# The first slots of a fused recurrent and ternary layer: another order of x tiles and weights on VectorE

### What is the reference?

```python
def reference(x, W_zf, b_zf, W_hf, b_hf, W_zs, b_zs, W_hs, b_hs, W_g, b_g, weight):   # x: 2 x 8192 x 512, float32
    def attn(x):
        z = sigmoid(x @ W_z + b_z)                # W_z = [W_zf, W_zs], W_h = [W_hf, W_hs]: 512 x 512
        h = scan(1 - z, z * (x @ W_h + b_h))      # h[t] = (1 - z[t]) * h[t-1] + z[t] * h~[t]
        return sigmoid(h @ W_g + b_g) * h
    def ffn(x):                                   # Hadamard transform, 4-bit activations, ternary weights
        xq = quantize(x @ H)
        return xq @ ternary(weight).T
    x = x + layernorm(attn(layernorm(x)))
    return x + layernorm(ffn(layernorm(x)))
```

### What does the change do?

- VectorE runs the negative slots in an order of their own (`first_slot`): statistics of the x tiles run two tiles ahead of the slot's own tile, instead of one, until tile 3, and tiles 4 and 5 are taken in slot -1.
- ScalarE squares the z weights in slot -5 instead of -4 and the h weights in -4 instead of -3; the high halves are written block by block (four 128x512 blocks), one slot later for the h weights and for the z weights.
- VectorE signals each scaled block, and writes the low half block by block. The z low half stands in slot -2 (before: -1); the h scaling stands in slot -1 (before: -2); the h low half stands first in slot 0's weight work.
- The second load of x (tiles 4 to 7) is issued in slot -3 instead of slot -5; the later loads of the ring follow two slots later each, except the last.

```diff
--- before.py
+++ after.py
@@ -318,10 +318,11 @@
 
                 if s == FIRST:
                     load(0, 0)
+                if s == -3:
                     sp.wait_ge(got_h, 32)
                     load(0, 1)
-                if s in range(-3, 7, 2) or s == 9:
-                    step, c = (1 + (s + 3) // 4, (s + 3) % 4 // 2) if s < 7 else (held - 1, B - 1)
+                if s in range(-1, 11, 2):
+                    step, c = 1 + (s + 1) // 4, (s + 1) % 4 // 2
                     if (step, c) == (1, 0):
                         sp.wait_ge(got_g, 16)
                     if (step, c) == (held - 1, B - 1):
@@ -451,18 +452,20 @@
                 nc.scalar.activation(sq, raw, ACT.Square).then_inc(squares, 1)
 
             def hi_half(n, raw, hi):
-                act.wait_ge(scaled, n + 1)
-                nc.scalar.activation(hi[:, :, :], raw, ACT.Copy).then_inc(w_hi_set, 1)
+                for b in range(NB):
+                    act.wait_ge(scaled, NB * n + b + 1)
+                    nc.scalar.activation(hi[:, b, :], raw[:, b, :], ACT.Copy).then_inc(w_hi_set, 1)
 
             def ahead(s):
-                if s == -4:
+                if s == -5:
                     act.wait_ge(got_z, 32)
                     square(0, raw_w[:, :, 0:D], sq_z)
-                if s == -3:
+                if s == -4:
                     act.wait_ge(got_h, 32)
                     square(1, raw_w[:, :, D:2 * D], sq_h)
+                if s == -2:
                     hi_half(0, raw_w[:, :, 0:D], wz_hi)
-                if s == -2:
+                if s == -1:
                     hi_half(1, raw_w[:, :, D:2 * D], wh_hi)
                 if s == 0:
                     act.wait_ge(cols, 1)
@@ -664,13 +667,13 @@
             def scale(n, raw, row):
                 ve_.wait_ge(scale_row, n + 1)
                 for b in range(NB):
-                    last = v.tensor_tensor(raw[:, b, :], raw[:, b, :], row, ALU.mult)
-                last.then_inc(scaled, 1)
+                    v.tensor_tensor(raw[:, b, :], raw[:, b, :], row, ALU.mult).then_inc(scaled, 1)
 
             def lo_half(n, raw, hi, low):
-                ve_.wait_ge(w_hi_set, n + 1)
-                ve_.wait_ge(scaled, n + 1)
-                v.tensor_tensor(low[:, :, :], raw, hi[:, :, :], ALU.subtract).then_inc(weights, 1)
+                for b in range(NB):
+                    ve_.wait_ge(w_hi_set, NB * n + b + 1)
+                    last = v.tensor_tensor(low[:, b, :], raw[:, b, :], hi[:, b, :], ALU.subtract)
+                last.then_inc(weights, 1)
 
             def column(ps):
                 return ps[:, :].rearrange("p (b t) -> p b t", b=NB)[:, :, 0]
@@ -679,22 +682,22 @@
 
             def ahead(s):
                 if s == -3:
-                    ve_.wait_ge(got_brow, 32)
-                    link(v.scalar_tensor_tensor(b_row[:, :], b_row[:, :], 2.0, b_row[:, :], ALU.mult, ALU.mult))
-                    link(v.tensor_scalar(b_row[:, :], b_row[:, :], TINY, None, ALU.max))
                     ve_.wait_ge(norms, 1)
                     powers(0, rows[:, 0, :], pZ[:, :])
                     scale(0, raw_z, rows[:, 0, :])
                 if s == -2:
-
+                    ve_.wait_ge(got_brow, 32)
+                    link(v.scalar_tensor_tensor(b_row[:, :], b_row[:, :], 2.0, b_row[:, :], ALU.mult, ALU.mult))
+                    link(v.tensor_scalar(b_row[:, :], b_row[:, :], TINY, None, ALU.max))
+                    lo_half(0, raw_z, wz_hi, wz_lo)
+                if s == -1:
                     ve_.wait_ge(norms, 2)
                     link(v.scalar_tensor_tensor(rows[:, 1, :], pH[:, :], 2.0 * D, b_row[:, :],
                                                 ALU.mult, ALU.add))
                     powers(1, rows[:, 1, :], rows[:, 1, :])
                     scale(1, raw_h, rows[:, 1, :])
-                if s == -1:
-                    lo_half(0, raw_z, wz_hi, wz_lo)
                 if s == 0:
+                    lo_half(1, raw_h, wh_hi, wh_lo)
 
                     ve_.wait_ge(b_ps, 1)
                     v.tensor_copy(raw_b[:, :, :].rearrange("p n b -> p (n b)"), pT[:, 0:3 * NB])
@@ -704,7 +707,6 @@
                         v.tensor_scalar(z_scale[:, n, :], inv[:, 0, :], sign / XSCALE, None, ALU.mult)
                         last = v.tensor_scalar(z_bias[:, n, :], raw_b[:, 0, :], sign, None, ALU.mult)
                     last.then_inc(cols, 1)
-                    lo_half(1, raw_h, wh_hi, wh_lo)
                     ve_.wait_ge(scale_col, 2)
                     link(v.reciprocal(inv[:, 1, :], column(pY)))
                     link(v.tensor_scalar(h_bias[:, :], column(pY), XSCALE, None, ALU.mult))
@@ -842,9 +844,32 @@
                 v.tensor_tensor(xs[:, kj % 2, 1, :], (pK if early(k) else pA)[:, :], xs[:, kj % 2, 0, :],
                                 ALU.subtract).then_inc(xs_ready, 1)
 
+            def first_slot(s, j):
+                k = s + XL
+                if s == FIRST:
+                    x_stats(0, 0, s - 1)
+                if s == -1:
+                    x_lo(k, k)
+                    ahead(s)
+                    x_stats(k + 1, (k + 1) % BODY, s - 1)
+                    batch(s, j)
+                    x_stats(k + 2, (k + 2) % BODY, s)
+                    return
+                batch(s, j)
+                if s < -2:
+                    x_stats(k + 2, (k + 2) % BODY, s)
+                if s in (-4, -2):
+                    x_lo(k, k)
+                ahead(s)
+                if s == -3:
+                    x_lo(k, k)
+
             def slot(s, j):
-                if isinstance(s, int) and s == FIRST:
-                    x_stats(0, 0, s - 1)
+                if isinstance(s, int) and s < 0:
+                    first_slot(s, j)
+                    return
+                if isinstance(s, int) and s < LOOP0:
+                    ahead(s)
                 if in_batch(s):
                     batch(s, j)
                 if active(s + SC):
@@ -876,7 +901,7 @@
                 if active(s + YS):
                     y_stats(s + YS, s)
 
-            run(ve_, slot, ahead)
+            run(ve_, slot)
 
 
         @block.tensor
```

### What does the profiler show before the change?

The page is one execution under the profiler, slowest core; times in us unless marked ns, Lnnn a source line. Parts: engine busy times, 40 slices in busy tenths (PEclk is TensorE's granted clock), DMA queues, the critical chain, the costliest instruction groups (busy, mean ns, idle before and its releaser), DMA issues. The chain is left out here.

```text
span 1362.6 us, 28004 instructions
## 1 busy us (share of the span) xinstructions
PE 1286.2 (94%) x7253; PEld 658.6 (48%) x7253; DVE 1145.0 (84%) x2656; ACT 1108.4 (81%) x1950; POOL 764.2 (56%) x1910
## 2 busy tenths in 40 slices
PE   1899999999999999999999999999999999999864
PEld 0345554555455555455555555555555455555432
DVE  5777888888888888888888888888888889887773
ACT  4556888888888888888888888888888888887674
POOL 3324655566565656566666656565656565656443
PEclk9999999999999999999999999999999999999997
DMA  8533244554544444444434444544454543332111
GB/s 223 158 69 78 55 95 100 114 112 101 123 100 89 104 117 106 112 111 111 106 82 117 103 120 101 123 101 98 93 123 100 119 105 86 76 87 54 55 39 47
DMA packets 298778, 136.73 MB, mean 100 GB/s; under 512 B 262492, under 2 KB 264936, under 8 KB 298728
## 3 DMA queue, kind: packets, MB, share of 16 engines
q1 hardware_dynamic: 295104, 131.64, 41.4%
q10 hardware_dynamic: 3624, 4.53, 1.0%
HBM read 38.08 MB, written 33.55 MB: 53 GB/s over the span
## 5 line engine op out<-in xcount | busy, mean ns | idle before, releaser
L945 PE MATMUL bankZ<-xT,wz_hi 128*128 128x512 f16 x1024 | 306.0, 381 | 20.2 <-DMA xT<-x_split 18.6
L945 PE MATMUL bankH<-xT,wh_hi 128*128 128x512 f16 x1024 | 304.6, 379 | 2.8 <-DVE h_scaled L836 2.8
L398 POOL TENSOR_TENSOR butterfly<-tn 128x256 f32<-128x256 f32 x118 | 85.7, 726 | 271.2 <-ACT tn L551 271.2
L501 ACT ACTIVATE bankG<-bankG,raw_biases,inverse_scales 128x512 f32<-128x512 f32 x128 | 96.2, 751 | 145.5 <-PE bankG L945 145.5
L945 PE MATMUL bankZ<-xT,wz_lo 128*128 128x512 f16 x512 | 194.6, 380 | 0.0
L945 PE MATMUL bankH<-xT,wh_lo 128*128 128x512 f16 x512 | 194.0, 379 | 0.0
L945 PE MATMUL bankG<-h_hi,wg_hi 128*128 128x512 f16 x512 | 194.0, 379 | 0.0
L945 PE MATMUL bankG<-h_lo,wg_hi 128*128 128x512 f16 x512 | 194.0, 379 | 0.0
L945 PE MATMUL bankG<-h_hi,wg_lo 128*128 128x512 f16 x512 | 194.0, 379 | 0.0
L945 PEld LDWEIGHTS bankZ<-xT,wz_hi 128*128 128x128 f16 x1024 | 98.2, 98 | 147.8 <-DMA xT<-x_split 20.3
L760 DVE SCALAR_TENSOR_TENSOR bankF<-bankF,w_row 128x512 f32<-128x512 f32 x128 | 89.5, 700 | 88.2 <-PE bankF L961 88.2
(11 more groups left out here) (150 smaller groups left out, 2995.1 us busy)
## 6 DMA issues: line engine op xcount, KB each, us to landing
x_ring<-in_x SPq DMA_DIRECT2D x32, 1024.0 KB, 6.0
out_dram<-x_ring SPq DMA_DIRECT2D x128, 256.0 KB, 2.5
xT<-x_split SPq DMA_TRANSPOSE x128, 3.1
tT<-t_split SPq DMA_TRANSPOSE x118, 3.0
raw_g<-in_W_g ACTq DMA_DIRECT2D x1, 1024.0 KB, 10.0
x_ring<-in_weight ACTq DMA_DIRECT2D x1, 1024.0 KB, 5.7
y<-in_W_zf ACTq DMA_DIRECT2D x1, 512.0 KB, 7.1
y<-in_W_zs ACTq DMA_DIRECT2D x1, 512.0 KB, 8.1
```

Source lines behind the costliest of these rows:

```text
L398: gp.tensor_tensor(u1[:, 0:D // 2], lo, hi, ALU.add)
L501: nc.scalar.activation(pG[:, :], pG[:, :], ACT.Sigmoid, bias=raw_b[:, 2, b:b + 1], scale=inv[:, 2, b:b + 1]).then_inc(gate_ready, 1)
L945: last = nc.tensor.matmul(ps[:, :], *operands[n], start=n == 0, stop=n == 3 * NB - 1)
```

### How long did it take before?

| | before |
|---|---|
| median of 3 runs | 1369.76 us (1368.92 to 1375.22) |
| the profiled execution, and its span | 1364.44 us, 1362.6 us |
| TensorE matmul (PE) busy | 1286.2 us, 94% |
| VectorE (DVE) busy | 1145.0 us, 84% |
| ScalarE (ACT) busy | 1108.4 us, 81% |
| GpSimd (POOL) busy | 764.2 us, 56% |
| mean DMA rate | 100 GB/s |

### Faster or slower?

The kernel needs nearly the same time, 0.31% less.

| | before | changed |
|---|---|---|
| median of 20 runs, side by side | 1368.91 us (1366.17 to 1375.22) | 1364.78 us (1362.16 to 1370.49) |
| ratio, 95% interval | | 0.9969 (0.9958 to 0.9980) |
| span of the profiled execution | 1362.6 us | 1361.6 us |
| PE, DVE, ACT, POOL busy | 94%, 84%, 81%, 56% | 94%, 84%, 81%, 56% |

The change takes 0.31% off: 4.2 us by the ratio, with an interval of 2.7 to 5.8 us. Busy times and shares hardly differ. (The trace after has 121 matmul records fewer, 7132 against 7253, beside 7253 weight loads in both; so PE's smaller busy time there is none of the gain.) The gain is made in the first 31 us.

The account below looks back on a forecast made before the run. The prediction took TensorE's start to be bound by its wait for the transposes, with VectorE setting that moment; an earlier start of about 5 us gave 1369.8 - 5 = 1365 us, range 1360.5 to 1369.

Parts of the forecast that it names:

- VectorE sets the start before: Ahead of the first z product: VectorE, busy 13.80 of 16 us, sets TensorE's start, writing tile 3's low half at 31.23 us.
- The scaling of the h weights comes off the path: On VectorE ahead of tile 3: 2.50 us of scaling and about 1.6 us of row arithmetic leave the path.
- Tile 1 still follows the z scaling, near 18.5 us: In the start-up: tile 1 still comes after the z weights' scaling, near 18.5 us, with transposes 1, 2 and 3 following.
- ScalarE's early square delays tile 0 by 1 to 2 us: On ScalarE in the start-up: squaring the z weights ahead of tile 0 delays tile 0 by 1 to 2 us.
- Transposes 1 to 3 at 3.7 us each with the second load between, the last landing near 30.5 us: Ahead of the first z product: transposes one after another, 3.7 us each, last near 30.5 us; TensorE starts about 5 us earlier.
- The low half of the h weights near 33 us instead of 35.3, in time for the h product: Ahead of the h product: the h weights' low half ends near 33 instead of 35.3 us, in time for it.
- An earlier start should be kept to the end: After the first z product: TensorE is busy 10.00 of 10 us, so the roughly 5 us gained should last.
- The slower ending: At start-up: stretched transposes leave TensorE's start no earlier and late gate weight work starves it; about 1373 us, chance of slower 0.06.

### Why was the prediction right, and where it was off?

The time fell by 0.31% (ratio 0.9969, interval 0.9958 to 0.9980), 1368.91 to 1364.78 us; 1365 us was forecast. The main cause: TensorE's first z product starts 5.31 us earlier, at 30.54 instead of 35.85 us, because the new order on VectorE has the low half of tile 3 written at 24.22 instead of 31.92 us, so that its transpose no longer waits for VectorE, and because the transposes ahead of it come earlier (tile 1's is issued near 18.7 us instead of 21.9: its low half and the landing of tile 0's transpose both come earlier). Put back alone in the changed kernel, the z weights' early squares and late bias row were worth 2.13 us of this start, the later h scaling 1.64, the later load 0.53. The lead is carried on at 5.02 us through the first 16 tiles.

That the forecast time was met to 0.2 us is in part luck: it took 5 us off 1369.8, the median of three runs; over 20 runs before took 1368.91, and the change took off 4.2 us (2.7 to 5.8).

- VectorE sets the start before: right in the main. TensorE waited 11.52 us for the transposes, and tile 3's transpose for VectorE. But just ahead of tile 3's low half VectorE itself stood idle for 1.96 us, waiting for ScalarE, and ScalarE had waited for GpSimd, one of whose operations took 2.31 us there instead of 0.19 (last section). So 1.96 of the 7.70 us by which tile 3 came earlier were no work of VectorE, a term that the prediction left out. ScalarE's row before, tile 3's normalisation:

```profile
29.79 0.78 ACT L510 ACTIVATE bankK<-x_ring,minus_mean_rstd,rstd 128x512 f32<-128x512 f32 x1 [2.16 <-POOL minus_mean_rstd L390]
```

- In the changed kernel the chain of transposes sets the start instead: tile 3's data are ready at 24.22 us, and its transpose waits until near 27.2 us for tile 2's.
- The scaling of the h weights comes off the path: right, but not the whole. Put back ahead of tile 3 in the changed kernel, it makes the start 1.64 us later and tile 0's scan 2.69. Moved alone in the old kernel it brings 2.06 us at the start and 0.82 at the scan.
- "Tile 1 still follows the z scaling, near 18.5 us": it ended at 18.11 us, before at 21.00 (20.34 + 0.66). The prediction used this gain without saying where it comes from. The z weights' squares one slot earlier, and the bias row (a wait of 2.22 us for its load and two operations of 0.69 and 0.43 us) behind the z scaling, made it: with these two put back alone, tile 1's low half ended at 21.18 us and tile 0's scan came 2.38 us later. The wait, before:

```profile
15.45 0.69 DVE L683 SCALAR_TENSOR_TENSOR q_plus_magic<-q_plus_magic 128x512 f32<-128x512 f32 x1 [2.22 <-DMA q_plus_magic<-in_b_hs]
```

- ScalarE's early square delays tile 0 by 1 to 2 us: mis-sized. Tile 0's high half started 0.4 us later (11.67 instead of 11.29 us).
- Transposes 1 to 3 at 3.7 us each with the second load between, the last landing near 30.5 us: the sum was right (the first z product starts at 30.54), the terms not, so the match is partly luck. They took 3.1, 5.3 and 3.1 us, where 3.7 is a median over transposes beside a load and without one; beside the load tile 2's took some 2.2 us more than the others. What the prediction left out is that the load's place also sets how long tile 0's transpose takes, and with it when tile 1's may start: 9.0 us before, 5.6 after, and 8.3 in the changed kernel with the load put back. Putting it back moved the start by only 0.53 us but tile 0's scan by 1.88, since tile 2 waits on ScalarE for tile 0's transpose and VectorE's work queues up behind.
- The low half of the h weights near 33 us instead of 35.3, in time for the h product: right. It ends at 32.33 us, and the h product starts at 34.49.
- "An earlier start should be kept to the end": shown to tile 16. In the two profiled executions 2.2 us of the 5.0 are gone by tile 124, about as much as the 2.3 us of further waits for transposes, and 1.0 us is left at the end; the repeated runs leave 2.7 to 5.8 us, so whether some of the gain is regularly given back is open.
- The slower ending (the load stretching the transposes, the gate's weights starving TensorE) did not come: in the changed kernel VectorE was busy 7.86 of the 10 us from 36 us on, and TensorE 9.84.

The parts do not add up as separate prices. The h scaling, the z weights' chain (squares and bias row) and the load, each put back alone in the changed kernel, cost 2.69, 2.38 and 1.88 us at tile 0's scan, 6.95 in sum, more than the 5.50 of the whole; at the first z product they cost 1.64, 2.13 and 0.53, 4.30 in sum, less than the 5.31 of the whole. Part of what the scan shows is TensorE's lower rate: the 12 matmuls of that first product took 5.00 us with the h scaling put back and 4.20 with the z chain, 3.95 in the changed kernel. In the old kernel the load's move and the h scaling's, each worth 0.8 to 0.9 us at the scan alone, together made it 0.71 us later, with a time ratio of 1.0002 (0.9982 to 1.0021). In that pair VectorE stood still for 3.67 us ahead of tile 4's statistics, which the old order puts ahead of tile 3 and which then wait for the later load. In the changed kernel they stand behind the h scaling and wait for nothing; that their new place is what makes the later load harmless is read from the traces, and no run moved them alone.

The splitting into blocks was not tried by itself. The trace gives it little at the z weights: their low half starts at 21.13 us, when VectorE comes to it, and takes 2.50 us in four pieces where it took 2.28 in one.

### What carries over to other kernels?

Ahead of the first product, list for each engine in what order it reaches the operands of that product, and put whatever the product doesn't need, with the waits that it brings along, behind them; an engine that works in order pays for a wait in the wrong place (2.22 us for the bias row here) even when the work behind it is ready. When a load is moved, move its first reader on the in-order engine as well, or that engine stands still for it (3.67 us where the load and the h scaling alone were moved). Judge parts of such a change by undoing them one by one in the final form: done alone in the old form, they hide behind the next limit.

### What did the runs show of the hardware?

A transpose takes longer beside a 1 MB load that was issued ahead of it: tile 0's transpose took 9.0, 8.8 and 8.3 us where the load was issued just ahead of it, 5.6 to 7.0 us where only the weights' and biases' loads were in flight, and a transpose with no load beside it 3.1 us. With the load moved alone in the old kernel it went from 9.0 to 6.6 us, with the load put back alone in the changed one from 5.6 to 8.3.

After TensorE's waits the first matmuls run at half rate, for a time that differed between kernels. In the rows of the first z product, matmuls of 512 columns start 0.43 us apart at first and 0.215 us later, that is 1.2 and 2.4 GHz by their columns. The granted clock of these windows reads 1.00, but that is no measurement there: the traces hold no clock record ahead of 44.6 us in the changed kernel and 50.2 us before. The lower rate lasted about 3 us before (after a wait of 11.5 us), 2.8 us in the changed kernel (after 3.6 us), and over 5 us in the old kernel with the h scaling alone moved (after 2.9 us), where it cut a 2.06 us earlier start to 0.82 us at tile 0's scan. The Trainium skill ("TensorE: Matmul & The Clock Gate", section "Wait — 56ns, not 53.3ns?") gives 426.7 ns from start to start at the lower clock and 215.7 ns at the higher for 512 columns; the rows agree, with 0.43 and 0.215 us.

A GpSimd operation on one column took 2.31 us instead of 0.19 beside a two-input VectorE operation. GpSimd's timeline, before (beside the z weights' low half, one operation from 26.89 to 29.17 us) and then after (beside the h weights' low half in four blocks, 29.85 to 32.33 us):

```profile
26.91 2.31 POOL L384 TENSOR_TENSOR minus_rstd<-rsqrt,minus_gain 128x1 f32<-128x1 f32 x1
```

```profile
30.09 0.49 POOL L384 TENSOR_TENSOR rstd<-rsqrt,gain 128x1 f32<-128x1 f32 x1
30.53 0.64 POOL L385 TENSOR_TENSOR minus_rstd<-rsqrt,minus_gain 128x1 f32<-128x1 f32 x1
31.26 0.52 POOL L387 TENSOR_TENSOR minus_mean_rstd<-mean_var,minus_rstd 128x1 f32<-128x1 f32 x1
```

Before, the operation ended as VectorE's did (29.22 and 29.17 us), and tile 3's normalisation waited for this GpSimd chain; beside the four blocks of about 0.62 us, the GpSimd operations took 0.49 to 0.64 us. In the changed kernel tile 3's chain runs ahead of the z weights' low half, and the same operation takes 0.19 us there, at 19.32 us. The Trainium skill ("SBUF — State Buffer", sections "Who interferes with whom" and "Summary: rules for kernel authors") says that a VectorE instruction with two SBUF inputs contends with a GpSimd instruction that reads SBUF, and that the second one to issue blocks until the first is finished; the trace agrees, with 2.31 us against one long instruction and 0.49 to 0.64 us against short ones.
